# A graph layer on one core: the order of the opening on ScalarE, SyncE and VectorE

**Trace summary.** The page is one execution under the profiler, slowest core; times in us unless marked ns, Lnnn a source line. Parts: engine busy times, 40 slices in busy tenths (PEclk is TensorE's granted clock), DMA queues, the critical chain, the costliest instruction groups (busy, mean ns, idle before and its releaser), DMA issues.

```text
span 493.6 us, 18839 instructions
## 1 busy us (share of the span) xinstructions
PE 458.0 (93%) x5765; PEld 412.6 (84%) x5765; DVE 392.3 (79%) x1268; ACT 305.5 (62%) x829; POOL 356.0 (72%) x381
## 2 busy tenths in 40 slices
PE   5895799999999999999999999999999999999860
PEld 5784698999898999899999889998989998999730
DVE  8761875978888888888888888888888888888675
ACT  3617775666657666666656666666576666666630
POOL 5776677777777777777777777777777777777731
PEclk9999799999999999999999999999999999999995
DMA  7985334454544454454444444445444443544410
GB/s 233 304 234 152 110 103 133 138 139 119 151 127 141 130 141 135 118 149 138 128 145 127 135 129 139 144 118 150 123 145 131 140 134 118 158 125 128 138 38 17
DMA packets 61097, 67.94 MB, mean 138 GB/s; under 512 B 13846, under 2 KB 41069, under 8 KB 61069
## 3 DMA queue, kind: packets, MB, share of 16 engines
q1 hardware_dynamic: 43821, 39.91, 26.3%
q0 software_dynamic: 11840, 24.27, 18.8%
q10 hardware_dynamic: 5408, 3.42, 2.5%
HBM read 62.66 MB, written 4.89 MB: 137 GB/s over the span
## 4 chain that ended last, share of the span: by engine, by line
PE 85%; DVE 5%; DMA 3%; issue 2%; SPq 1%; POOL 1%; ACT 1%; DVEq 0%; POOLq 0%
PE pre L885 38%; PE pre L868 21%; PE pagg L916 12%; PE pagg L925 3%; PE pnx L840 3%; PE pagg L919 3%; PE pna L858 2%; PE pre L808 1%; DMA src_d<-src 1%; POOL gath L532 1%; DMA lhs<-in_efT 1%; DVE node_ids L1027 1%; ACT parts L714 1%; DVE aggcnt L1014 1%; PE pnx L847 1%
## 5 line engine op out<-in xcount | busy, mean ns | idle before, releaser
L532 POOL DMA_INDIRECT gath<-psrc_d,idx x354 | 336.2, 950 | 112.9 <-issue 99.6
L885 PE MATMUL pre<-parts,pick 128*128 128x128 bf16 x3450 | 207.7, 219 | 0.0
L885 PEld LDWEIGHTS pre<-parts,pick 128*128 128x128 bf16 x3450 | 201.3, 99 | 3.2
L683 ACT ACTIVATE h<-pre 128x512 f32<-128x512 f32 x104 | 61.7, 593 | 95.6 <-DVE pre L1261 73.1
L868 PE MATMUL pre<-win,lhs 128*128 128x128 f32 x800 | 117.1, 290 | 0.6 <-issue 0.6
L1270 DVE TENSOR_TENSOR pick<-pna,node_ids 128x640 bf16<-128x640 uint16 x230 | 99.8, 484 | 3.5 <-ACT pna L675 0.9
L868 PEld LDWEIGHTS pre<-win,lhs 128*128 128x128 f32 x800 | 98.2, 194 | 4.9 <-issue 0.7
L646 ACT ACTIVATE lhs<-dstb,base_col 64x512 f32<-64x512 int32 x104 | 73.4, 706 | 18.7 <-DMA lhs<-in_efT 18.1
L916 PE MATMUL pagg<-h,onehot 128*64 128x128 f32 x832 | 69.3, 288 | 6.0 <-DVE onehot L1254 2.9
L1261 DVE TENSOR_TENSOR pre<-pre,gath 128x512 f32<-128x512 f32 x100 | 63.3, 633 | 12.7 <-issue 8.1
L649 ACT ACTIVATE lhs<-lhs 64x512 f32<-64x512 f32 x104 | 65.2, 627 | 3.3
(11 more groups left out here) (153 smaller groups left out, 384.4 us busy)
## 6 DMA issues: line engine op xcount, KB each, us to landing
dstb<-in_dst_flat SPq DMA_DIRECT2D x100, 128.0 KB
lhs<-in_efT SPq DMA_DIRECT2D x100, 128.0 KB
gath<-psrc_d,idx POOLq DMA_INDIRECT x354
win<-pdst_d SPq DMA_DIRECT2D x100, 32.0 KB
xT_blk<-in_xT SPq DMA_DIRECT2D x25, 64.0 KB
x_all<-in_x SPq DMA_DIRECT2D x25, 64.0 KB
xT_all<-in_xT SPq DMA_DIRECT2D x6, 256.0 KB, 7.2
srcb<-src_d SPq DMA_DIRECT2D x23, 64.0 KB
```

Of the source, the lines that this page charges most:

```text
L532: nc.gpsimd.indirect_dma_start(out=gath[:, j, c, :], out_offset=None, in_=psrc_d, in_offset=bass.IndirectOffsetOnAxis(ap=idx[:, j, c:c + 1 ...
L683: nc.scalar.activation(h[:, j, :, :], pre[j][:, :].rearrange("p (c f) -> p c f", f=D), ACT.Silu).then_inc(h_ready, 1)
L885: mm = nc.tensor.matmul(pre[j][:, PC * D:(PC + 1) * D], lhsT=pick[PICKED.index(j)][:, b, :], rhs=parts[:, k, b, :], start=False, stop=(b = ...
```

**Starting point.**

| what | value |
|---|---|
| median of three runs | 495.27 us (493.75 to 496.09) |
| the profiled execution's own time, its span | 495.38 us, 493.6 us |
| PE busy, whole span | 458.0 us (93%) |
| POOL busy, whole span | 356.0 us (72%); `gath` from `psrc_d` x354: 336.2 us, 950 ns each, 112.9 us idle before them |
| DVE, ACT busy | 392.3 us (79%), 305.5 us (62%) |
| PE busy in 0 to 15, 15 to 25, 25 to 35, 35 to 50, 50 to 62 us | 7.53, 9.04, 10.00, 8.49, 9.71 us |
| granted clock in 50 to 62 us, elsewhere before 450 us | 0.72, 1.00 |
| PE busy in 62 to 95 and 95 to 450 us | 33.00 of 33, 355.00 of 355 us |
| `node_ids` (L1027), `parts` middle piece (L714) | 3.54 us on DVE, 2.85 us on ACT |

**Computes.**

```python
h_src, h_dst = x[src], x[dst]
messages = silu(concat([h_src, h_dst, edge_features]) @ W1 + b1) @ W2 + b2
aggregated = segment_sum(messages, dst) / clip(count, 1)
gate_in = concat([x, aggregated])
gate, transform = sigmoid(gate_in @ Wg + bg), tanh(gate_in @ Wt + bt)
updated = gate * x + (1 - gate) * transform
normed = (updated - mean) * rsqrt(var + 1e-5) * gamma + beta
out = layernorm(x + normed)
```

**Patch.**

- ScalarE: a new `first_silus` does the four silus of iteration 0 together, with the first half of the middle table piece and one `onehot_T` of iteration 1 between them; the other half, the other `onehot_T`s and `next_idx` come in `body(0)`; the fourth `onehot_T` stands behind the first silu of iteration 1, and `halve` in iteration 1's second group. ScalarE also makes `node_ids`, and issues four DMAs fewer.
- SyncE: iteration 1's edge loads go out for all four groups (AHEAD 4 for 2), ahead of the store of the source numbers (`src16`), which is followed by the four loads taken from ScalarE.
- VectorE: `base_col` is made early; `node_ids` is gone; `ident16`, `pair`, `biasw` and `cblk` are set behind the tables; `rows_back(0)` comes two chunks later; the third table piece is made in two halves, the first one ahead of the iterations.
- TensorE: `turn_rows(0)` at table chunk 9 for 5; the wait for the whole of `prep` stands behind iteration 0's products.

The diff, cut to its core:

```diff
-AHEAD = 2
+AHEAD = 4
-TURN_AT = 5
+TURN_AT = 9
@@ SyncE
-            sp.wait_ge(src16_ready, 1)
-            sp.dma_start(src16_d, src16[:, :]).then_inc(src16_out, 16)
+            def store_sources():
+                sp.wait_ge(src16_ready, 1)
+                sp.dma_start(src16_d, src16[:, :]).then_inc(src16_out, 16)
+            def load_rest():
+                sp.dma_start(w2T[:, :], W2T).then_inc(wgt_in, 16)
+                sp.dma_start(b2c[:, :], b2).then_inc(wgt_in, 16)
+                sp.dma_start(gamma_bc[:, :], gamma.to_broadcast([P, D])).then_inc(bc_in, 16)
+                sp.dma_start(beta_bc[:, :], beta.to_broadcast([P, D])).then_inc(bc_in, 16)
...
             sp.wait_ge(win_in, 16)
-            sp.wait_ge(src16_out, 16)
             sp.wait_ge(flag_ready, 1)
...
-                run_iterations(sp, body, {1: early_edges})
+                early_edges()
+                store_sources()
+                load_rest()
+                run_iterations(sp, body)
@@ ScalarE
+            act.wait_ge(prep, NODE_P)
+            nc.scalar.activation(node_ids[:, :, :], iota_f[:, 0:NB].rearrange("p (b a) -> p b a", a=1)
+                                 .to_broadcast([P, NB, P]), ACT.Identity, bias=node_p[:, 0:1],
+                                 scale=float(P)).then_inc(ids_ready, 1)
             act.wait_ge(xT_in[EDGES_AT], 16)
...
+            def split_rest(k):
+                half_of = slice(k * (NB // 2), NB if k else NB // 2)
+                act.wait_ge(rest_ready, k + 1)
+                nc.scalar.activation(parts[:, 1, half_of, :], rest[:, half_of, :], ACT.Copy).then_inc(part_ready[1], 1)
+            def first_silus():
+                silu(0, 0)
+                silu(0, 1)
+                split_rest(0)
+                silu(0, 2)
+                onehot_T(1, 0)
+                silu(0, 3)
...
+                    if first(i):
+                        if j == 2:
+                            split_rest(1)
+                        if j in (1, 2):
+                            onehot_T(1, j)
+                        if j == NG - 1:
+                            next_idx(1, 0)
+                        continue
-                    if j == 0 and near(i, j, 3) and not first(near(i, j, 3)[0]):
+                    if j == 0 and not (isinstance(i, int) and i == 1):
                         onehot_T(*near(i, j, 3))
...
                     silu(i, j)
-                    if first(i) and j < NG - 1:
-                        onehot_T(1, j)
-                    if first(i) and j == NG - 1:
-                        next_idx(1, 0)
-                        act.wait_ge(rest_ready, 2)
-                        nc.scalar.activation(parts[:, 1, :, :], rest, ACT.Copy).then_inc(part_ready[1], 1)
+                    if j == 0 and isinstance(i, int) and i == 1:
+                        onehot_T(1, 3)
+                    if j == 1 and isinstance(i, int) and i == 1:
+                        halve()
...
                 load_weights()
-                run_iterations(act, body, {1: halve, 2: keep_fold})
+                first_silus()
+                run_iterations(act, body, {2: keep_fold})
@@ VectorE
+            dve.wait_ge(base_in, 16)
+            nc.vector.tensor_copy(base_f[:, :], base_i[:, :]).then_inc(prep, 1)
+            done(6)
+            nc.vector.tensor_scalar(base_col[:, :], base_f[:, :], -1.0, node_f[:, 0:1], ALU.mult,
+                                    ALU.add).then_inc(prep, 1)
-            (node_ids, ident16, pair, biasw, cblk: node_ids to ScalarE, the others behind the tables)
...
-            rows_back(0)
             dve.wait_ge(b1_in, 16)
             for n in range(NCH, 2 * NCH):
+                if n == TURN_AT:
+                    rows_back(0)
                 keep_chunk(n)
...
                     if isinstance(i, int) and i == 1 and j == 1:
-                        dve.wait_ge(part_ready[1], 1)
-                        for b0 in range(0, NB, FEW):
-                            ...
-                        last.then_inc(part_ready[2], 1)
+                        third_piece(1).then_inc(part_ready[2], 1)
...
                 take_rest(NB // 2, NB)
+                third_piece(0)
+                dve.wait_ge(ids_ready, 1)
@@ TensorE
-                pe.wait_ge(prep, PREP)
-                pe.wait_ge(pair_ready, 1)
                 pe.wait_ge(pdst_sb, NCH)
                 for j in range(NG):
                     ...
                     first_products(j)
+                pe.wait_ge(prep, PREP)
+                pe.wait_ge(pair_ready, 1)
                 run_iterations(pe, body)
```

More of the change, by code:

```diff
@@ L240, in gnn_kernel @@
         prep = sem("prep")
-        PREP = 22
-        BASE_COL = 15
+        PREP = 21
+        BASE_COL = 7
+        NODE_P = 4
+        ids_ready = sem("ids_ready")
         PREP_IDENT = 5
@@ L438, in _ @@
                                  pst[:, t, lo:hi, :]).then_inc(sent, 16)
-            sp.wait_ge(src16_ready, 1)
-            sp.dma_start(src16_d, src16[:, :]).then_inc(src16_out, 16)
+            def store_sources():
[6 more added lines that the diff above has]
+                sp.dma_start(beta_bc[:, :], beta.to_broadcast([P, D])).then_inc(bc_in, 16)
             def load_sources(i):
-                if not (isinstance(i, int) and i == OPENING):
+                if isinstance(i, int) and i == OPENING:
+                    sp.wait_ge(src16_out, 16)
+                else:
                     take_waits(sp)
@@ L596, in load_weights @@
                                        (wa[:, 0:D], Wg[D:2 * D, :]), (wa[:, D:2 * D], Wt[D:2 * D, :]),
-                                       (vec[0:1, 2 * D:3 * D], bg), (vec[0:1, 3 * D:4 * D], bt),
-                                       (w2T[:, :], W2T), (b2c[:, :], b2)):
+                                       (vec[0:1, 2 * D:3 * D], bg), (vec[0:1, 3 * D:4 * D], bt)):
                     act.dma_start(dst_ap, src_ap).then_inc(wgt_in, 16)
-                act.dma_start(gamma_bc[:, :], gamma.to_broadcast([P, D])).then_inc(bc_in, 16)
-                act.dma_start(beta_bc[:, :], beta.to_broadcast([P, D])).then_inc(bc_in, 16)
             def halve():
@@ L708, in body @@
                     silu(i, j)
-                    if first(i) and j < NG - 1:
-                        onehot_T(1, j)
-                    if first(i) and j == NG - 1:
-                        next_idx(1, 0)
-                        act.wait_ge(rest_ready, 2)
-                        nc.scalar.activation(parts[:, 1, :, :], rest, ACT.Copy).then_inc(part_ready[1], 1)
+                    if j == 0 and isinstance(i, int) and i == 1:
+                        onehot_T(1, 3)
+                    if j == 1 and isinstance(i, int) and i == 1:
+                        halve()
                     if j == 0 and closed(i, 1) is not None:
                         stage_xg(*in_turn(closed(i, 1)))
-                    if j > 0 and not first(i) and near(i, j, 3):
+                    if j > 0 and near(i, j, 3):
                         onehot_T(*near(i, j, 3))
@@ L815, in _ @@
                     pe.wait_ge(bad_ready, 1)
-                    pe.wait_ge(prep, PREP)
+                    pe.wait_ge(prep, PREP_IDENT)
                     for q in range(NQ):
@@ L875, in open_picks @@
                 if isinstance(i, int) and i == OPENING:
-                    for k in range(PIECES):
-                        pe.wait_ge(part_ready[k], 1)
+                    pe.wait_ge(part_ready[0], 1)
+                    pe.wait_ge(part_ready[1], 2)
+                    pe.wait_ge(part_ready[2], 1)
                 pe.wait_ge(pick_ready[PICKED.index(j)], i - (OPENING - 1))
@@ L1025, in _ @@
                                       [:, :, PICKED[q] * GT + PC]).then_inc(srcf_ready, 1)
-            done(4)
-            nc.vector.tensor_scalar(node_ids[:, :, :], iota_f[:, 0:NB].rearrange("p (b a) -> p b a", a=1)
-                                    .to_broadcast([P, NB, P]), float(P), node_p[:, 0:1], ALU.mult,
+            dve.wait_ge(base_in, 16)
+            nc.vector.tensor_copy(base_f[:, :], base_i[:, :]).then_inc(prep, 1)
+            done(6)
+            nc.vector.tensor_scalar(base_col[:, :], base_f[:, :], -1.0, node_f[:, 0:1], ALU.mult,
                                     ALU.add).then_inc(prep, 1)
[L1030 to L1040, removed]
             def keep_chunk(n):
@@ L1059, in _ @@
                 keep_chunk(n)
-            dve.wait_ge(base_in, 16)
             dve.wait_ge(tab_in, 32)
-            nc.vector.tensor_copy(base_f[:, :], base_i[:, :]).then_inc(prep, 1)
             nc.vector.tensor_copy(dst_f[:, :], dst_i[:, :]).then_inc(prep, 1)
-            done(14)
-            nc.vector.tensor_scalar(base_col[:, :], base_f[:, :], -1.0, node_f[:, 0:1], ALU.mult,
-                                    ALU.add).then_inc(prep, 1)
             nc.vector.tensor_tensor(slack[:, :], base_f[:, :], open_i[:, :], ALU.subtract).then_inc(prep, 1)
+            done(8)
```

(32 more changed lines are left out.)

**After the run.** Run time went down by 0.55%.

The changed kernel takes 491.99 us (median of 5 runs, 491.75 to 492.81) where the kernel before took 495.27 us (its median is of five runs as well, not of three). The medians differ by 3.28 us. The ratio is 0.9945, with a 95% interval of 0.9924 to 0.9966; by that ratio the gain is 2.7 us, between 1.7 and 3.8. I had forecast 4.45 us and a time of 490.8 us. The profiled execution took 492.73 us, with a span of 490.9 us (before: 495.38 and 493.6).

What follows compares the result with a forecast made beforehand. The prediction took GpSimd's back-to-back gathers to bound the kernel; removing its three stalls of 0.83, 1.21 and 2.41 us (sum 4.45) from 495.27 gave 490.8 us, between 489.3 and 493.0.

Steps and rivals of the forecast that it cites:

- That the end follows GpSimd and not TensorE: Whole kernel: it ends on GpSimd's 370 back-to-back gathers, so the end moves by GpSimd's gain alone, 4.45 us.
- The 1.21 and 2.41 us of stalls for iteration 1's sums: GpSimd's opening: two stalls beyond the usual 0.30 us, predicted to go because iteration 1's sums will be ready in time.
- The 0.83 us for the store of the source table: GpSimd's opening: a 0.83 us stall for this store, predicted to go because the last pieces are copied sooner.
- That what follows the last gather keeps its 20.8 us: Kernel's end: 20.8 us follow the last gather; the forecast let the end move by GpSimd's gain alone.
- That TensorE would be 8 to 9 us earlier: Start of iteration 2 on TensorE: 8 to 9 us earlier; what exceeds GpSimd's gain becomes waiting on gathers near the end.
- The way to the slower side: Over 23 iterations: TensorE's gaps drop its clock to mean 0.97, 18.0 us per iteration, about 502 us; slower given 0.03.

**Why the prediction was right in its mechanism and too large in its size.**

**The main cause.** The change made the kernel 3.28 us faster by the medians (495.27 to 491.99 us; 1.7 to 3.8 us by the interval of the ratio) because two stalls of GpSimd in the opening, of 1.21 and 2.41 us beyond the usual gap, went away; GpSimd sends one gather per 1.25 us without a pause up to the last one, which came 3.51 us earlier (472.76 to 469.25 us), and the end hangs on it. Each stall had waited for VectorE to add the gathered rows of an earlier group (at 46.26 and 57.73 us), and that sum for ScalarE's one-hots, which had stood 5.30 and 2.32 us for their edge loads. With GpSimd held back by 9.1 us the changed kernel became 7.9 us slower. With TensorE held back by 1.9 us it took 491.80 us, no longer than without. And the kernel before with nothing but iteration 1's edge loads sent early took 492.64 us, with both stalls gone.

**That the end follows GpSimd and not TensorE**: right. TensorE shows no gap from 62 to 450 us before and after, and looks like the limit by its 93% of busy time. But it was 6.9 us earlier at iteration 2 and the time fell by 3.3. A busy share does not tell the two apart when both engines take nearly the same time for an iteration (17.46 us by TensorE's groups, 17.5 by GpSimd's gathers). The Trainium skill, "GPSIMD Engine Reference", section "Key points", has gathers as work that only GpSimd can issue. The traces agree: all 370 stand on GpSimd, in both kernels.

**The 1.21 and 2.41 us of stalls for iteration 1's sums**: right, both went, in full. I had named early edges and ScalarE's order together. The runs part the edges from the rest: the kernel before with nothing but the early edge loads has neither stall, at 492.64 us; the changed kernel with the edge loads put back has the first at 1.50 us and not the second, at 492.90 us. Which part of that rest takes the second away was not run. By VectorE's timeline 2.01 of the 4.00 us by which the sum came earlier are the third table piece made in halves, which I had not named, and the others fit ScalarE's order. So most of the diff is not needed for this gain: ScalarE's new order, the id table moved to it and the later preparations make TensorE 3.1 us earlier still, and no run shows a use of that here.

**The 0.83 us for the store of the source table**: this is the step that failed. I wrote that the last pieces "are now copied sooner", and took the landing to follow. Before, VectorE's last copy ended at 17.17 us, after the change at 16.95: 0.22 us sooner, since the checks of the edge table still came first and the first piece of x landed at 7.00 for 5.86 us. The store then took 8.1 us from its issue to landing, for 7.7. The gather behind it started at 25.95 for 25.71 us, a difference within the spread: in the seven kernels without added traffic the first read of the stored table started between 25.27 and 26.14 us. What moves it is the load of the DMA engines, which moved 325 GB/s from 15 to 25 us with a busy share of 1.09 (317 GB/s and 1.09 before): with a copy of 512 KB added and VectorE's copies in their place, that gather came at 27.93 us. I should have looked at the landing and not at the copy that released the issue.

**That what follows the last gather keeps its 20.8 us**: missed, it was 21.65 us in the profiled execution. I had seen that TensorE would wait on gathers near the end, and priced it at nothing. It stood 3.42 us, and its next products took 1.12 us for 0.66, at a granted clock of 0.50 from 466 to 472 us; the last group's sums came 5.82 us behind the last gather for 4.97. In the changed kernel with the edge loads put back and in the kernel before with the early loads alone, TensorE was some 3 us less early, its products there took 0.66 us, and it was 4.96 and 4.99 us. In the four other experiments the clock fell there and it was 5.59 to 6.80 us. The Trainium skill, "TensorE: Matmul & The Clock Gate", section "Part 1: The HAM clock gate", has two levels, 1.2 GHz for an array that was idle and 2.4 GHz for a busy one; the trace agrees: granted 1.00 until 465 us, 0.50 from 466 us, and products of 0.66 and 1.12 us. That this costs the changed kernel time in the median is not shown: the kernel before with the early edge loads alone kept its clock there and measured 492.64 us, which is no faster.

**That TensorE would be 8 to 9 us earlier**: it was 6.9. Nothing hung on it, as long as it exceeded GpSimd's gain. The edge loads, forecast some 8 us earlier, went out 5.3 us earlier for the first group and 8.1 for the third (27.16 for 32.46 us, 29.99 for 38.06).

**The way to the slower side**, a clock that drops throughout the iterations, did not come about: the granted clock was 1.00 from 35 to 450 us, also in 50 to 62 us, where it was 0.72 before.

The sum in its terms: forecast 0.83 + 1.21 + 2.41 = 4.45 us. Measured -0.24 + 3.62 + 0.13 = 3.51 us at the last gather, less 0.8 us behind it, 2.7 us in the span of the profiled executions; the medians of all runs differ by 3.28.

**What to carry to other kernels.**

When two engines are both close to full, find the one whose last instruction the end waits for, and count what can move there: as long as its own instructions stay the same, its stalls beyond its usual gap are an upper bound for any gain in the opening, whatever the other engine wins. Before making a large reordering, try its smallest part: here moving eight loads ahead of one small store gave all that the runs can measure of a change to four engines. And a DMA that is issued into full DMA engines may land no earlier for being issued earlier: here its landing followed their load.

**What the runs showed of the hardware.**

- A gather of 128 rows of 512 bytes holds GpSimd 0.94 us, with 0.30 us to the next, in every kernel. In the opening some take 1.03 to 1.20 us; over the 353 steps the pace of kernels without such stalls differs by up to 1.5 us (441.8 to 443.3 us), which is as much as many changes are worth. The Trainium skill, "GPSIMD Engine Reference", section "Key points", says that GpSimd shares its SBUF interfaces with VectorE, with contention when VectorE reads two inputs there. The trace fits that in places: the gather at 47.64 us took 1.03 us while VectorE subtracted the table pieces; no run here took that work away.
- In the kernel with four gathers more, two were issued at 26.14 and 27.38 us, while the DMA engines were full, and their landing held the next one until 32.42 us.
- TensorE's first products after 3.42 us of standing took 1.12 us for 0.66. In the kernel with two gathers more they took 1.12 us after 2.29 us of standing, and in the kernel before 0.66 us after 0.68. In the opening of the kernel before the granted clock went from 1.00 to 0.50 at 51 us, in the second of two times of standing, of 2.04 and 1.72 us.
- The store of the last output block, the same in each kernel, ended the span 4.6 to 4.7 us behind the start of its issue in six kernels and 3.2 us in the other two (the one with two gathers more and the one with four), which moves a single time by 1.4 us. With one profiled execution of each, it is open whether the kernel or the execution decides.
